# Two Sinkhorn chains in step: operations grouped by chain instead of by kind

## The diff under test

In both helpers the two loops over the chains become one. VectorE takes product and sum of chain 0, then product and sum of chain 1; ScalarE takes logarithm and exponential of chain 0, then of chain 1. `k_start`, `k_middle` and `k_final` are as they were.

```diff
@@ ScalarE, k_steps
                 for m in range(m0, m1):
                     for c in range(NCHAIN):
                         k_log(c, nb + m, batch, m % 2 == 1)
-                    for c in range(NCHAIN):
                         k_recip(c, nb + m, batch, m % 2 == 1)
```

## The computation

```python
x = x + attn(cond(x, A, B, id1))        # low-rank adapters, sigmoid attention with causal mask
x = x + ffn(cond2(x, A2, B2, id2))
# inside ffn, for each of 128*64 tokens: a 4x4 matrix Z = logits / tau
def step(carry, _):
    u, v = carry
    u = -logsumexp(Z + v[..., None, :], axis=-1)
    v = -logsumexp(Z + u[..., :, None], axis=-2)
    return (u, v), None
(u, v), _ = scan(step, (u0, v0), None, length=50)
H_res = exp(Z + u[..., :, None] + v[..., None, :])
# then out = (mix of the 4 streams by H_res) + H_post * ((streams weighted by H_pre) @ W_branch)
```

## Baseline

| what | value |
|---|---|
| time, median of 3 | 826.96 us |
| profiled execution | 835.04 us, span 833.2 us |
| VectorE busy | 510.9 us (61%) |
| ScalarE busy | 321.8 us (39%) |
| TensorE matmul busy | 559.2 us (67%) |
| product L1004, 388 of them | 170.5 us busy, 487 and 473 ns mean |
| sum L1011, 388 of them | 142.8 us busy, 408 ns mean |
| logarithm L677, 396 | 100.9 us busy, 256 ns mean |
| exponential L682, with `lrow` | 38.6 us busy, 240 ns mean |

### Profiler output for the unedited kernel

One profiled execution on the slowest core, in us unless ns is written; L12 is line 12 of the kernel. 1 busy time (PEld: TensorE's weight loads), 2 busy tenths in 40 slices (PEclk: granted clock), 3 DMA queues, 4 the chain that ended last, 5 costly groups with the idle time before them and its releaser, 6 DMA issues. The chain is left out here.

```text
span 833.2 us, 16113 instructions
## 1 busy us (share of the span) xinstructions
PE 559.2 (67%) x5516; PEld 391.1 (47%) x5516; DVE 510.9 (61%) x1250; ACT 321.8 (39%) x1168; POOL 245.5 (29%) x276
## 2 busy tenths in 40 slices
PE   3867777767646565375523858656576569898786
PEld 3656665656535454364512434333333335555453
DVE  6000035454588889888889699998888962232232
ACT  0312235353456655655553344444444411111110
POOL 0103065657433134121004322232121323334330
PEclk9869999999965666666655896796566879899898
DMA  8937469867641244040080075556163679979784
GB/s 243 365 110 273 140 209 375 309 245 233 233 155 54 102 155 156 4 152 1 2 293 35 26 249 201 215 221 227 61 217 130 224 258 336 318 276 366 288 321 184
DMA packets 64180, 165.83 MB, mean 199 GB/s; under 512 B 8885, under 2 KB 30146, under 8 KB 63810
## 3 DMA queue, kind: packets, MB, share of 16 engines
q1 hardware_dynamic: 51330, 134.46, 44.6%
q0 software_dynamic: 8448, 26.55, 10.0%
q10 hardware_dynamic: 4352, 4.20, 1.5%
HBM read 124.62 MB, written 44.76 MB: 203 GB/s over the span
## 5 line engine op out<-in xcount | busy, mean ns | idle before, releaser
L542 PE MATMUL ps<-cbuf 128*64 128x256 f32 x1024 | 165.0, 471 | 93.1 <-DVE xt L1223 43.9
L542 PEld LDWEIGHTS ps<-cbuf 128*64 128x64 f32 x1024 | 83.5, 165 | 159.4 <-issue 85.5
L1223 DVE TENSOR_TENSOR xt<-xt,ps 128x512 f32<-128x512 f32 x128 | 83.9, 680 | 112.1 <-PE ps L550 112.0
L1379 POOL TENSOR_TENSOR ubuf<-d_all,u_all 128x512 f32<-128x512 f32 (+1 forms) x64 | 70.6, 1125 | 249.1 <-PE ps L521 229.8
L1011 DVE TENSOR_REDUCE small<-st 128x64 f32<-128x256 f32 x388 | 142.8, 408 | 0.0
L1004 DVE TENSOR_TENSOR st<-kc,uv 128x256 f32<-128x256 f32 x196 | 87.5, 487 | 17.7 <-ACT uv L682 16.9
L1004 DVE TENSOR_TENSOR st<-kr,uv 128x256 f32<-128x256 f32 x192 | 83.0, 473 | 18.8 <-ACT uv L682 18.5
L677 ACT ACTIVATE lcol<-small 128x64 f32<-128x64 f32 x196 | 49.9, 256 | 103.5 <-DVE small L1011 96.6
L677 ACT ACTIVATE lrow<-small 128x64 f32<-128x64 f32 x200 | 51.0, 256 | 94.8 <-DVE small L1011 85.6
L806 ACT ACTIVATE cbuf<-ps 128x512 f32<-128x512 f32 x64 | 36.0, 587 | 131.4 <-PE ps L521 131.4
L421 PE MATMUL ps<-xt,bt 128*32 128x128 f32 x2048 | 86.0, 336 | 0.1
(11 more groups left out here) (138 smaller groups left out, 745.1 us busy)
## 6 DMA issues: line engine op xcount, KB each, us to landing
xt<-in_x SPq DMA_DIRECT2D x32, 1024.0 KB, 8.6
xt<-in_xrow SPq DMA_DIRECT2D x32, 1024.0 KB, 7.9
out<-xt SPq DMA_DIRECT2D x32, 1024.0 KB, 4.9
cbuf<-tab_t SPq DMA_DIRECT2D x128, 128.0 KB, 3.3
cbuf<-in_a2c SPq DMA_DIRECT2D x1, 4096.0 KB, 15.0
tab_c<-bt SPq DMA_DIRECT2D x1, 2048.0 KB, 7.2
tab_t<-av ACTq DMA_DIRECT2D x16, 128.0 KB
tab_t<-soft ACTq DMA_DIRECT2D x16, 128.0 KB
```

The source lines that it names most:

```text
L542: pe.matmul(ps[64 * q:64 * q + 64, 4 + j, h * HD:(h + 1) * HD], ut[:, u, j, n * P + 64 * q:n * P + 64 * q + 64], t2[:, u, 2 * j + q, :], s ...
L1223: dve.tensor_tensor(v, v, ps[:, 4 + j, :], ALU.add).then_inc(f_ok[j], 1)
L1379: pool.tensor_tensor(ubuf[:, b, :].rearrange("p (k r) -> p k r", r=R), bc(d_all[:, pair, :].rearrange("p g k -> p (g k)"), 2, [P, 32, R]), ...
```

## Expected

VectorE's rate was taken to set the pace in most Sinkhorn steps. 24 us gained in empty steps against 25 us lost in steps with other work made +1 us: 828 us, range 819 to 838.

## Timing with the edit

The edit cost 1.5% of the run time.

The changed kernel takes 840.34 us (median of 4 runs, 836.81 to 844.15) against 827.83 us (825.68 to 831.82, 4 runs): ratio 1.0148, 95% interval 1.0105 to 1.0192. It is 12.5 us slower.

A forecast was written before the change was run, and what follows sets the result against it.

The forecast's parts named there:

- the gain of the empty steps: Sinkhorn loop steps without other VectorE work: 72 waits for the exponential, 0.33 us gained each, 24 us in all.
- The loss: Loop steps with other VectorE work behind them: 114 steps at 0.22 us each, 25 us lost.
- Product and sum lose their overlap, 0.22 us a step: VectorE's product-sum pairs: each loses about 0.11 us, so a step's four operations take 1.55 us instead of 1.33.
- An empty step falls from 1.88 to 1.55 us: Loop steps without other VectorE work: chain 0's round shortens to 1.45 us, below VectorE's 1.55, so the step saves 0.33 us.
- The sum is +1 us: Whole kernel: 24 us gained against 25 us lost, the +1 us all on the path since TensorE waits for VectorE.
- No operation is added or removed: Sinkhorn loops: the operations stay the same, each lasting about 0.42 us; only the sum moves right behind its product.
- The way to the other side, 815 us: Steps with other work hide half their loss in existing TensorE and ScalarE waits; faster by over 1% got 0.18.

## Review

### Why the prediction was wrong

The main cause of the 12.5 us (1.48%, interval 1.05 to 1.92%): VectorE sets the pace of the Sinkhorn loops, and putting each sum right behind the product that it reads makes every step's four operations longer on that engine, from 1.33 to 1.57 us, while only the 72 steps that used to end in idle time, with no other VectorE work behind them ("empty" below), get anything back. The change of VectorE's order alone, with ScalarE's as before, took 876.6 us beside 830.5 us; that of ScalarE's alone 821.5 us. VectorE's order on top of ScalarE's thus costs 19 us. With nearly all of GpSimd's products shrunk to almost nothing the same exchange cost 803.6 - 797.7 = 5.9 us; about 5 us more, in stage A, come with GpSimd's full products.

The term of the sum that failed most is the gain of the empty steps, forecast as 24 us. In the profiled runs they gave 13.1 us: 12.9 us in stage C and 0.2 us in stage A. The loss, forecast as 25 us, came to 23.5 us.

- **"Product and sum lose their overlap, 0.22 us a step": right, slightly low.** Two independent operations of 0.42 us start 0.33 us apart; a sum that reads the product ahead of it starts 0.45 us after it. That is 0.12 us a pair and 0.24 us a step. The forecast's own figures give it too: 0.42 + 0.03 - 0.33 is 0.12, where it took 0.11. The 110 steps with other VectorE work behind them cost 27.0 us more where GpSimd was small.
- **"An empty step falls from 1.88 to 1.55 us": right in kind, 0.02 us too much.** It falls to 1.57 us. The 72 waits for the exponential (35.4 us) shrank to 3 (1.6 us), but 34 us of idle time gone are only 72 x 0.30 = 22 us of steps, not the 24 of the forecast, as the longer four operations eat part of it.
- **"The sum is +1 us": mis-sized by the rounding of both terms.** It was the difference of 24 and 25 us, each off by 0.02 to 0.03 us a step. With 0.12 us a pair the forecast's own counts give 114 x 0.24 = 27 less 72 x 0.31 = 22, or +5 us. The pair of kernels with small GpSimd products shows 5.9 us in whole, 5.7 us in the two stretches of the loops and 6.6 us in the steps alone.
- **"No operation is added or removed", and so none gets longer: the step that failed.** The sum took every product at 0.42 us. GpSimd's products hold those of VectorE, and the changed order puts them in each other's way. A causal mask of 1.26 us on GpSimd used to lie beside two sums and 0.47 us of idle time, where it cost nothing; now all 8 masks in the loops catch a product of VectorE and stretch it to 1.4 to 1.5 us, 8.2 us in all. Against that GpSimd's `mbd` products hold VectorE 2.3 us less than before. Stage A grew by 11.4 us, and by 6.6 us with GpSimd's products small. The 31 empty steps of stage A, which by the forecast should have given 10 us, gave 0.2 us (58.4 to 58.2 us); with the mask alone shrunk they took 50.2 us. The Trainium skill (SBUF — State Buffer, Who interferes with whom) states that a VectorE instruction with two SBUF inputs contends with a GpSimd instruction that reads SBUF, and that `tensor_reduce` never does on trn2. The traces agree: sums beside a mask last 0.40 to 0.42 us, the product beside it 1.42 us.
- **The way to the other side, 815 us**, in which the loss hides in waits that are there anyway, was not seen: the steps with other work paid the full 0.24 us each where GpSimd was small, and VectorE's waits for ScalarE's softmax logarithm were 17.5 us both before and after.
- **The range, 819 to 838 us, missed by 2 us.** A sum of two large terms that cancel wants the range of the terms, and both things that were left out, the rounding and GpSimd, lie on the same side.

What stays open: the whole times give the exchange alone 1.011 and the full change 1.0148, and the intervals overlap, so that GpSimd's share is known from the stretches of stage A (about 5 us), one profiled execution of each kernel, and not from the totals. With the mask alone shrunk in both orders the totals still differed by 10.1 us. The stretches of the loops account for 8.7 us of the 12.5; whether the rest is spread of the runs (7 us within the changed kernel's four) or lies behind the loops was not settled. Stage C's stretch moved by 4.7 us in the old order and by 2.6 us in the new one when only stage A's mask was shrunk, and whether that is GpSimd's products falling beside other products of VectorE was not shown.

### What to carry to other kernels

On an engine that sets the pace, order operations so that neighbours don't read each other's results, and regroup by chain only on the engine that waits: here ScalarE's half of the change alone gave 9 us and VectorE's half on top of it took 19. Before counting idle time as a gain, look what other engines do in it: a GpSimd product with SBUF operands that costs nothing beside reductions and idle time costs a microsecond beside a two-input product. Where a forecast is the difference of two large terms, measure each step of the pattern to the last digit and count the steps of each kind.

### What the runs showed of the hardware

- A VectorE operation of 128x256 float32 (0.42 us) that reads the result of the one ahead of it starts 0.45 us after it, an independent one 0.33 us after it. Here the two differ by 0.12 us a pair, 0.24 us a step. The Trainium skill (VectorE: DVE Perf Modes, The DRAIN you can't avoid) measured eight copies with a semaphore after each and with one after the last alone, and found the same time, so that the semaphore cost nothing extra. In this kernel a wait for the operation directly ahead does cost the 0.12 us, and the measurement decides.
- ScalarE shows the same: in the kernel with its half of the change alone, a logarithm started 0.16 us after the other chain's exponential, while an exponential that reads its own logarithm started 0.27 us after it, as the timeline of stage C has it:

```profile
492.25 0.26 ACT L682 ACTIVATE uv<-lcol 128x64 f32<-128x64 f32 x1
492.41 0.24 ACT L677 ACTIVATE lcol<-small 128x64 f32<-128x64 f32 x1
...
492.68 0.26 ACT L682 ACTIVATE uv<-lcol 128x64 f32<-128x64 f32 x1
```

- A held product ends about 0.28 us after the GpSimd operation that holds it. A mask that started at 436.56 us and took 1.26 us ended at 437.82 us; the product that started at 436.68 us and took 1.42 us ended at 438.10 us, and behind the other masks of the changed kernel's loops it was 0.28 us as well. So what a hold costs depends on how early in the GpSimd operation the product starts.
